# Attention: ScalarE's copy of the side bank ahead of the exponential in the second half of each unit

### Which function is being tuned?

```python
q = (x @ Wq.T + bq).reshape(b, s, HEADS, HEAD_DIM)
k = (x @ Wk.T + bk).reshape(b, s, HEADS, HEAD_DIM)
v = (x @ Wv.T + bv).reshape(b, s, HEADS, HEAD_DIM)
attn = jnp.einsum('bqhd,bkhd->bhqk', q, k) / np.sqrt(HEAD_DIM).astype(np.float32)
attn = jax.nn.softmax(attn, axis=-1)
attn = attn * head_mask[None, :, None, None]
out = jnp.einsum('bhqk,bkhd->bqhd', attn, v).reshape(b, s, HIDDEN)
return out @ Wo.T + bo
...
x = x + 0.5 * _L0_ffn_ref(_layernorm(x, axis=-1), ...)
x = x + _L0_attn_ref(_layernorm(x, axis=-1), ...)
x = x + 0.5 * _L0_ffn_ref(_layernorm(x, axis=-1), ...)
```

### What was edited?

ScalarE's program of a batch runs, for each unit and half, an exponential and then the piece of that half. With the change the order in the second half is turned round: first the piece, then the exponential. The first half stays as it was, and so do all instructions, their buffers, and the programs of the other engines.

```diff
             def batch(b, is_first, is_last):
                 for u in range(UNITS):
                     for half in range(2):
+                        if half == 1:
+                            pieces(b, u, half, is_first)
                         exponential(b, 2 * u + half)
-                        pieces(b, u, half, is_first)
+                        if half == 0:
+                            pieces(b, u, half, is_first)
```

### What does the profiler show before the change?

The page is one execution under the profiler, slowest core; times in us unless marked ns, Lnnn a source line. Parts: engine busy times, 40 slices in busy tenths (PEclk is TensorE's granted clock), DMA queues, the critical chain, the costliest instruction groups (busy, mean ns, idle before and its releaser), DMA issues. The chain is left out here.

```text
span 1737.0 us, 26229 instructions
## 1 busy us (share of the span) xinstructions
PE 1410.1 (81%) x8158; PEld 791.3 (46%) x8158; DVE 1359.2 (78%) x2729; ACT 1101.5 (63%) x1688; POOL 948.7 (55%) x1040
## 2 busy tenths in 40 slices
PE   5788679994488898898988999888877785888846
PEld 4566556773233333333333334333325564666624
DVE  6887758884578888888888888888838774999838
ACT  5655357773167777777677776777667553666623
POOL 3777733223654655467554774543303772677765
PEclk9999889998589999999899998999988887999968
DMA  6411368883111111012111101111001114777727
GB/s 236 165 48 51 100 196 259 252 255 124 60 52 50 51 50 51 33 38 64 51 54 50 63 22 50 54 45 48 15 2 52 50 50 146 234 233 231 224 80 283
DMA packets 76459, 181.26 MB, mean 104 GB/s; under 512 B 19776, under 2 KB 21408, under 8 KB 76000
## 3 DMA queue, kind: packets, MB, share of 16 engines
q1 hardware_dynamic: 53408, 141.74, 25.2%
q0 software_dynamic: 21376, 37.03, 6.7%
q10 hardware_dynamic: 1536, 0.80, 0.2%
HBM read 105.03 MB, written 55.30 MB: 92 GB/s over the span
## 5 line engine op out<-in xcount | busy, mean ns | idle before, releaser
L2071 DVE TENSOR_REDUCE attn_neg_max<-attn_p_score 128x2 f32<-128x1024 f32 x512 | 623.4, 1222 | 117.2 <-PE attn_p_score L1725 112.6
L1876 ACT ACTIVATE attn_exps<-attn_p_score 128x1024 f32<-128x1024 f32 x512 | 521.6, 1025 | 221.5 <-PE attn_p_score L1711 219.0
L1725 PE MATMUL attn_p_score<-k_pack,q_pack 32*128 32x512 f32 x1024 | 262.9, 512 | 44.5 <-ACT attn_exps L1876 24.3
L1742 PE MATMUL attn_p_o<-attn_exps,values 128*32 128x512 f32 x2048 | 280.6, 620 | 8.7 <-ACT attn_o_raw L1882 3.3
L1711 PE MATMUL attn_p_score<-q_pack,k_pack 32*128 32x512 f32 x1024 | 256.3, 505 | 2.8 <-DVE attn_neg_max L2071 2.8
L750 POOL DMA_INDIRECT rows<-send_rows,queue_slots x208 | 213.1, 1025 | 80.3 <-issue 60.2
L1711 PEld LDWEIGHTS attn_p_score<-q_pack,k_pack 32*128 32x128 f32 x1024 | 95.4, 184 | 270.0 <-issue 237.7
L1369 POOL DMA_INDIRECT results<-own_y,own_to_row x156 | 156.5, 1003 | 69.9 <-issue 43.6
L333 POOL DMA_INDIRECT attn_both<-results,queue_found_at x128 | 127.2, 994 | 43.1 <-issue 33.8
L1976 POOL DMA_DIRECT2D q_pack<-attn_max_rows x128 | 78.9, 618 | 123.8 <-ACT attn_max_rows L1870 119.4
L1725 PEld LDWEIGHTS attn_p_score<-k_pack,q_pack 32*128 32x128 f32 x1024 | 96.8, 187 | 94.5 <-ACT attn_exps L1876 73.7
(11 more groups left out here) (391 smaller groups left out, 3230.9 us busy)
## 6 DMA issues: line engine op xcount, KB each, us to landing
own_own<-own_weights SPq DMA_DIRECT2D x78, 640.0 KB, 4.6
own_rows<-rows SPq DMA_DIRECT2D x78, 264.0 KB, 3.5
results<-own_y SPq DMA_DIRECT2D x39, 256.0 KB, 4.8
q_pack<-attn_q_high SPq DMA_DIRECT2D x32, 256.0 KB
k_pack<-attn_k_high SPq DMA_DIRECT2D x32, 256.0 KB
sum_both<-results SPq DMA_DIRECT2D x16, 512.0 KB, 7.0
own_weights<-weights_pack SPq DMA_DIRECT2D x1, 5120.0 KB, 16.0
rows<-in_pad SPq DMA_DIRECT2D x16, 264.0 KB, 3.7
```

The lines of the kernel that those rows point to most:

```text
L1725: last = nc.tensor.matmul(score_bank("max", b, n)[:, j % 2, :], pack["q"][b.par][rows, g, t * P:(t + 1) * P], pack["k"][b.par][rows, g, :] ...
L1742: last = nc.tensor.matmul(p_o[h * COLS:(h + 1) * COLS, :], values[b.par][:, t, g * QUAD + h, :], exps[(2 * u + h // 2) % len(exps)][:, h % ...
L1876: nc.scalar.activation(exps[n % len(exps)][:], score_bank("exp", b, n)[:], ACT.Exp, scale=inv_sqrt)\
L2071: V.tensor_reduce(neg_max[g % 2][:, j:j + 2, t], score_bank("max", b, n)[:], AX.X, ALU.max, negate=True).then_inc(max_read, 1)
```

### What were the times without the change?

| what | value |
|---|---|
| time before, median of 3 (lowest to highest) | 1734.44 us (1734.11 to 1741.0) |
| the profiled execution, its own time | 1738.76 us |
| its span | 1737.0 us |
| busy over the span: TensorE, VectorE, ScalarE, GpSimd | 1410.1, 1359.2, 1101.5, 948.7 us |
| attention, 465 to 1305 us (840 us), busy: TensorE, VectorE, ScalarE, GpSimd | 740.87, 696.97, 609.34, 439.00 us |
| exponentials (L1876) | 512 of 1025 ns, 221.5 us idle before them |
| row maxima (L2071) | 512 of 1222 ns, 117.2 us idle before them |

### What did the forecast say?

Loop order, not a full engine, sets attention's pace: TensorE's max scores wait for exponentials. Cost of 2 to 5 us less 1 to 3 us won at GpSimd: about +1 us, so 1735.5 us, range 1728 to 1746.

### Faster or slower?

New time over old: 0.9963, so close to no change.

| | before | after |
|---|---|---|
| time, median of 20 runs (lowest to highest) | 1739.05 us (1729.98 to 1750.16) | 1732.05 us (1725.42 to 1742.15) |
| ratio, 95% interval | | 0.9963 (0.9945 to 0.9981) |
| the profiled execution's own time | 1738.76 us | 1733.31 us |
| its span | 1737.0 us | 1731.5 us |
| attention, first to last exponential scores | 816.2 us | 811.1 us |

The kernel became a little faster: 7.0 us by the medians, 3 to 10 us by the interval. That is less than 0.5%, but the interval excludes no change at all; the prediction had about 1 us slower. In the traces nearly all of the difference, 5.1 of 5.5 us, lies in attention.

The account below looks back on a forecast made before the run.

Parts of the forecast that it names:

- a cost of 2 to 5 us for later exponentials: Attention, second halves: eight to ten copies a batch delay exponentials, 0.1 to 0.3 us a batch, times 16 batches.
- a gain of 1 to 3 us at GpSimd: Max rows leave a microsecond sooner, so GpSimd goes on sooner; 1 to 3 of TensorE's 14.9 us waiting for max parts won.
- in unit 3 the exponential would start 0.1 us later: Copy into ot goes first; exponential at about 902.4 instead of 902.32, delaying max scores of 903.40 and projection of 903.89.
- what counts is whether the exponential of the second half ends later: Attention loop: TensorE's next max scores wait for the exponential freeing their bank, 73.7 us in 132 weight-load waits.
- hardly gains: The next exponential, at 903.76, was to gain hardly anything, as its scores come only shortly before.

### Why was the prediction wrong: the first batch and two copies were left out of the sum?

The change lets ScalarE copy the side bank (the one PSUM bank through which TensorE's transposes and projections go) before the exponential in the second half of each unit. A unit is 128 tokens of four heads, and a batch has 16 of them. In each half of a unit TensorE makes scores for ScalarE's exponential and scores for VectorE's row maximum (the max scores), which need the bank of an earlier exponential. The prediction was 1735.5 us (1728 to 1746), about 1 us slower than the 1734.44 us known then. Measured side by side the kernel became 0.37% faster (ratio 0.9963, 0.9945 to 0.9981; 1739.05 to 1732.05 us), so the direction was wrong. That 1732.05 us lies inside the stated range says little for the sum behind it: the range is wider than the whole effect. The sum was a cost of 2 to 5 us for later exponentials less a gain of 1 to 3 us at GpSimd; both terms measured nothing in the places they were charged to, and the places that did gain were not in it.

**The main cause: copies that TensorE or GpSimd waits for come one exponential sooner, in the first batch and in two units of every later one.** With the new order in the first batch alone, that batch took 55.18 us instead of 58.31; over all profiles it averaged 56.4 us in the new order (three, 55.2 to 57.8) and 58.8 us in the old (three, 58.1 to 60.0), 2.4 us. TensorE's clock differs in these profiles; at the same clock the order alone brought 1.7 us by unit 5 (step 3). With the new order only in the units that copy the q and k projections, each ordinary later batch (one in which no gate logits are made) took 50.21 to 50.25 us instead of 50.37; 13 such batches make 1.8 us. With it in all other units of the later batches, next to nothing: 50.33 to 50.36 us. The two parts make about 4.2 us, which lies inside the 3.3 to 9.6 us of the interval; the rest of the 7.0 us between the medians has no cause that was shown. This split rests on the traces. The times of the three part kernels (ratios 0.9983, 1.0001 and 0.9986, each with an interval that holds 1) are too rough to show it.

**Step 1, the cost of the later exponential: its size at the place was right, its effect on the time was not.** The prediction read that in unit 3 the exponential would start 0.1 us later and push max scores and projection of unit 4 with it. It does start about 0.07 us later (1.19 instead of 1.12 us after the transposes of the normalised output begin), and the max scores start 0.24 us behind the exponential scores instead of 0.18. But the projection starts 0.67 us behind them in both profiles. Before:

```profile
903.22 0.50 PE L1711 MATMUL attn_p_score<-q_pack,k_pack 32*128 32x512 f32 x2
...
903.89 0.97 PEld L1772 LDWEIGHTS attn_p_x<-wo,attn_ot 128*128 128x128 f32 x8 [0.30 <-ACT attn_ot L1886]
```

After, the two are at 901.30 and 901.97. The prediction tied the projection to the max scores alone. But before, the profile puts its wait down to the copy into ot, which ended at 903.84 (903.25 + 0.59). After, that copy is long done, and the projection starts 0.43 us behind the start of the max scores (901.54 to 901.97); by that distance the max scores of before would have let it start at 903.83. So it stood behind two things at once. The change takes the copy away, and the later max scores use up just what that frees. Here and in units 8 and 9 the shifted waits cancel (unit 9: 0.966 + 2.229 before, 0.885 + 2.312 us after). So the 2 to 5 us that the prediction charged for later exponentials were zero: with the new order in all units but those of q and k, an ordinary batch did not get longer. That, in the full change, TensorE's waits for exponentials grew from 73.7 to 79.3 us in sum cost nothing either; the sum of such a wait says nothing where another wait would have ended at the same time.

**Step 2, the gain by side bank copies that TensorE asks for at once: left out of the sum.** The prediction held that what counts is whether the exponential of the second half ends later, and of the next exponential it said only that it "hardly gains". Two places of every batch tell otherwise. In unit 12 TensorE stood still until the copy of q had left the side bank. Before, batch 9:

```profile
928.62 0.50 PE L1711 MATMUL attn_p_score<-q_pack,k_pack 32*128 32x512 f32 x2
...
928.65 0.68 ACT L392 ACTIVATE attn_q_full<-attn_p_x,bq 128x512 f32<-128x512 f32 x1
...
929.22 1.03 ACT L1876 ACTIVATE attn_exps<-attn_p_score 128x1024 f32<-128x1024 f32 x1
...
929.47 0.47 PE L369 MATMUL attn_p_x<-attn_xt_high,wk_high 128*128 128x512 f32 x1 [0.17 <-ACT attn_q_full L392]
```

After:

```profile
925.35 0.69 ACT L392 ACTIVATE attn_q_full<-attn_p_x,bq 128x512 f32<-128x512 f32 x1 [0.37 <-PE attn_p_x L371]
...
926.67 0.50 PE L1711 MATMUL attn_p_score<-q_pack,k_pack 32*128 32x512 f32 x2
...
927.00 0.50 PE L1725 MATMUL attn_p_score<-k_pack,q_pack 32*128 32x512 f32 x2
...
927.43 0.50 PE L369 MATMUL attn_p_x<-attn_xt_high,wk_high 128*128 128x512 f32 x1
```

The copy is done before the first scores of unit 12. The projection of k starts 0.76 instead of 0.85 us behind its unit's first scores; the max scores, which the later exponential pushes back by 0.15 us, now end last. With only this copy turned round, the first half of unit 12 fell from 1.73 to 1.65 us and unit 13 stayed.

The other place is unit 13. Before, its first exponential starts 0.60 us behind its scores, as the copy of k stands in front of it, and the max scores of the second half wait for that exponential:

```profile
931.78 0.50 PE L1711 MATMUL attn_p_score<-q_pack,k_pack 32*128 32x512 f32 x2
...
931.81 0.68 ACT L392 ACTIVATE attn_k_full<-attn_p_x,bk 128x512 f32<-128x512 f32 x1
...
932.38 1.03 ACT L1876 ACTIVATE attn_exps<-attn_p_score 128x1024 f32<-128x1024 f32 x1
...
933.45 0.18 PEld L1725 LDWEIGHTS attn_p_score<-k_pack,q_pack 32*128 32x128 f32 x2 [0.44 <-ACT attn_exps L1876]
...
933.46 0.50 PE L1725 MATMUL attn_p_score<-k_pack,q_pack 32*128 32x512 f32 x2
```

With only the copy of k turned round, the same batch:

```profile
937.30 0.50 PE L1711 MATMUL attn_p_score<-q_pack,k_pack 32*128 32x512 f32 x2
...
937.85 1.02 ACT L1876 ACTIVATE attn_exps<-attn_p_score 128x1024 f32<-128x1024 f32 x1
...
938.92 0.18 PEld L1725 LDWEIGHTS attn_p_score<-k_pack,q_pack 32*128 32x128 f32 x2 [0.27 <-ACT attn_exps L1876]
```

These max scores start 1.62 instead of 1.68 us behind the unit's first scores, the 0.06 us by which unit 13 fell (1.056 + 2.198 to 1.173 + 2.021 us); unit 12 stayed. Yet the exponential behind the moved copy started 0.33 us later (0.87 instead of 0.54 us behind its scores), so a later exponential of the second half and a shorter batch go together here.

ScalarE gives no other way past such a copy. The Trainium skill (PSUM — Partial Sum Buffer, "Engine vs sequencer instructions") has the queues of ScalarE, VectorE and GpSimd as strict FIFO; the trace agrees, as every exponential starts behind the piece written ahead of it.

**Step 3, GpSimd: max rows that come sooner gained nothing; GpSimd holds TensorE at another place.** The prediction gave 1 to 3 us to max rows that reach GpSimd sooner. With the new order in the units of the max rows (and of ot, x and the batches sent early) GpSimd's waits for them fell from 119.4 to 77.2 us, its waits for the maxima rose from 128.8 to 147.0 us, and the batches kept their length. TensorE's 14.9 us in 13 waits (of the weight load) for max parts, from which the prediction took its gain, were 4.5 us ahead of the first batch, 2.45 us in it, and 0.72 us in eleven later batches; with the full change the last were still 0.72 us each, and only the one in the first batch fell, to 0.73 us. That batch was never looked at on its own. There a second half carries two copies, and they come late in a chain: in unit 2, x and its high part, then GpSimd's low part, then the projection of q; in units 3 and 4, q, k and their high parts, then GpSimd's low parts, then its max parts, then TensorE's transpose of the maxima in unit 5. Before:

```profile
490.68 0.51 PE L369 MATMUL attn_p_x<-attn_xt_high,wq_high 128*128 128x512 f32 x1 [1.76 <-POOL attn_xt_low L420]
...
493.76 0.63 ACT L399 ACTIVATE attn_q_high<-attn_q_full 128x512 fp32r<-128x512 f32 x1
...
497.63 1.26 POOL L425 TENSOR_TENSOR attn_k_low<-attn_k_full,attn_k_high 128x512 fp32r<-128x512 f32 x1 [1.81 <-ACT attn_k_high L399]
...
499.42 0.28 PE L1751 MATMUL attn_p_x<-ident,attn_max_parts 128*32 128x128 f32 x1 [2.14 <-POOL attn_max_parts L1969]
...
500.19 1.94 PE L1742 MATMUL attn_p_o<-attn_exps,values 128*32 128x512 f32 x8
```

With the new order in the first batch alone:

```profile
490.89 0.50 PE L369 MATMUL attn_p_x<-attn_xt_high,wq_high 128*128 128x512 f32 x1
...
492.60 0.63 ACT L399 ACTIVATE attn_q_high<-attn_q_full 128x512 fp32r<-128x512 f32 x1
...
497.42 1.27 POOL L425 TENSOR_TENSOR attn_k_low<-attn_k_full,attn_k_high 128x512 fp32r<-128x512 f32 x1
...
499.22 0.28 PE L1751 MATMUL attn_p_x<-ident,attn_max_parts 128*32 128x128 f32 x1 [0.79 <-POOL attn_max_parts L1973]
...
499.87 1.06 PE L1742 MATMUL attn_p_o<-attn_exps,values 128*32 128x512 f32 x8
```

The first scores of attention start at 475.56 us in the one and at 477.08 us in the other. From there the transpose comes at 23.87 us before and at 22.13 us with the new order, with the low clock in the same units up to it: 1.7 us sooner. Turning only unit 2 round brought 1.0 to 1.2 us of it, but left the wait of 2.14 us. From the transpose to the second batch it took another 1.4 us less (33.05 instead of 34.44 us): before, TensorE ran at half clock for some 3.4 us right behind the long wait, and in the new order at the full clock. Whether the shorter wait kept the clock up isn't shown. With the full change profiled again the wait was 0.79 us too, and yet the clock fell 1.4 us behind the transpose and the rest took 35.05 us.

**What stays open.** TensorE's clock moves single executions by nearly as much as the change does. In eight profiles the fourth, eighth and twelfth batch took 51.1 to 51.2 us at the full clock and up to 55.2 us with a stretch at the lower one; against three batches of 51.15 us that was 0 to 6.0 us in sum, with 5.3 us in the profile before and 3.9 and 3.0 us in the two of the change. Part of the 5.1 us by which attention differs in the two first profiles, about 1 us, is this. The fourth batch had a stretch at the low clock in both profiles of the full change and also in one with only unit 2 of the first batch and unit 12 of the later ones turned round, not in the others; whether the order has a part in it wasn't settled.

### What carries over to other kernels?

If an in-order engine has a piece whose input is ready before its main operation's, ask who waits for the piece, and look at that consumer unit by unit: the gain sits in the few places where a small wait (here 0.17 us, thirteen times) names the piece as releaser or a main operation stands right behind it, and in the first turn of the loop, where the pieces are other ones. A main operation that starts 0.1 us later costs nothing where its consumer waits for the piece as well. Cut a periodic trace into its periods and compare them place by place: here that resolves 0.01 us of an ordinary unit, while the time itself scatters by 5 us and more.

### What did the runs show of the hardware?

In the first batch TensorE's lower clock mostly came behind a wait of 2.1 us. With TensorE at the full clock ahead of the wait, all three profiles with 2.11 or 2.14 us of idle time before the transpose of unit 5 had it at half clock right behind (eight products with the values 1.94 instead of 1.06 us). The four with 0.41 or 0.79 us did not, though one of them fell 1.4 us behind the transpose, around the start of unit 6, and lost 2 us. The profile before over the stretch behind the wait:

```profile
499.70:503.40 3.70, 3.70 (x21) 1.24 (x20) 1.70 (x2) 1.68 (x3) 2.19 (x3) 0.54 0.78 276
```

and after:

```profile
499.00:502.70 3.70, 3.70 (x32) 1.47 (x28) 3.15 (x4) 2.94 (x4) 1.87 (x3) 1.00 0.74 255
```

But one profile with a wait of 2.56 us kept the full clock behind it, so the length of the wait alone does not decide. In the later batches up to the twelfth the clock fell only behind the gate logits (16 small matmuls, 1.95 us), 1.7 to 3.6 us after their start, in 10 of 24 cases.

The Trainium skill (TensorE: Matmul & The Clock Gate, "Part 1: The HAM clock gate") gives the clock gate two states, 1.2 and 2.4 GHz, and tells of one kernel whose count of slow matmuls differed from run to run. The trace agrees with both: score pairs take 0.79 or 0.50 us, and with the full change the eighth batch took 53.70 us in one execution and 52.75 us in the other.

A copy of 0.59 us held ScalarE for only 0.51 us before the next exponential started (903.25 to 903.76). The Trainium skill (ScalarE: Activation LUTs, "What ACT_TABLE_LOAD costs") says that ACTIVATE instructions back to back overlap by about 93 ns; here it is 0.08 us, and 0.11 us for the copy of q (0.68 us, but 0.57 us from 928.65 to 929.22).
